# A first gather pass whose first 32 tiles go to another tile, and 23.6 MB of zeroing issued at another place

## The edit

GpSimd gathers the first 32 tiles of the pass into `X`, the node-feature tile, after `asrc_made` (a point early in the softmax), and after these 16 tiles into the ring. TensorE takes the first two turns from `X`, with its two turns written out in place of a loop, and the ring from the third turn on. GpSimd refills a ring slot as before, when the quad that used it is done; the first such refill is of tile 48 and waits for tiles 32 to 35. SyncE issues the zeroing after `wgt_made`, directly ahead of the first loads of `x_old`. Two semaphores are folded into `const`.

```diff
@@ sync engine @@
-            sp.wait_ge(sem("zero_made"), 1)
+            sp.wait_ge(sem("const"), 11)
             sp.wait_ge(sem("w0_loaded"), 16 * 6)
+            km = rounds(sp)
...
+            sp.wait_ge(sem("x_kept"), 16)
+            sp.wait_ge(sem("handed"), HANDED["wgt_made"])
             for n in range(HALF):
                 row = zeros[:, :] if n else bias_row
                 sp.dma_start(part_d[n].rearrange("(p b) f -> p b f", p=P), row.unsqueeze(1).to_broadcast([P, BLOCKS + 1, D])) \
                     .then_inc(sem("parts_zeroed"), 16)
             for (width, c), v in zip(CONVS, more_d):
                 sp.dma_start(v.rearrange("(p b) (c f) -> p (b c) f", p=P, f=D), zeros[:, :].unsqueeze(1).to_broadcast([P, width * BLOCKS, D])) \
                     .then_inc(sem("more_zeroed"), 16)
-            km = rounds(sp)
...
-            sp.wait_ge(sem("x_kept"), 16)
-            sp.wait_ge(sem("handed"), HANDED["wgt_made"])
             with sp.Fori(0, km) as k:
...
                 for u in range(2):
                     load_x(0, u, u)
@@ gpsimd @@
+            for u in range(2):
+                pool.wait_ge(sem(f"group_stored{u}"), 8 * GROUPS)
+            pool.wait_ge(sem("x_kept"), 16)
+            pool.wait_ge(sem("cols_done"), 10)
+            pool.sem_inc(sem("turn"), 1)
+            pool.wait_ge(sem("handed"), HANDED["asrc_made"])
+            for t in range(LAG * TURN):
+                pool.indirect_dma_start(X[:, t * P:(t + 1) * P], None, tab[0][:, :],
+                                        bass.IndirectOffsetOnAxis(SRC[:, t:t + 1], 0)).then_inc(sem("ahead_in"), 16)
...
-                    for t in range(T):
-                        if t == 0 or t % QUAD == 0 and t >= SLOTS:
-                            pool.wait_ge(sem("mm_done"), kq + max((t - SLOTS) // QUAD + 1, 0) + 1)
+                    ahead = LAG * TURN if p == 0 else 0
+                    for t in range(ahead, T):
+                        if t == ahead or t % QUAD == 0 and t >= ahead + SLOTS:
+                            filled = (t - SLOTS) // QUAD + 1 if t > ahead else 0
+                            pool.wait_ge(sem("mm_done"), kq + filled + 1)
                             pool.sem_inc(sem("turn"), 1)
@@ tensor engine @@
-                    def tile(g, s, e, slot, landed, end):
-                        if e % 2 == 0:
+                    def tile(g, s, e, slot, landed, end, ahead=None):
+                        if e % 2 == 0 and ahead is None:
                             pe.wait_ge(sem(f"pair_in{slot // 2}"), landed)
+                        if ahead == 0:
+                            pe.wait_ge(sem("ahead_in"), 16 * LAG * TURN)
...
-                            ins = mm(PS[:, s, ch * QWIN:(ch + 1) * QWIN], ring[:, slot, ch * P:(ch + 1) * P], hot, start=e == 0 and ch == 0, stop=e == end, skip_group_check=True)
+                            rows = ring[:, slot, ch * P:(ch + 1) * P] if ahead is None else X[:, ahead * P:(ahead + 1) * P]
+                            ins = mm(PS[:, s, ch * QWIN:(ch + 1) * QWIN], rows, hot, start=e == 0 and ch == 0, stop=e == end, skip_group_check=True)
```

More of the change, by code:

```diff
@@ L407, in block_cols2, with turns @@
             return v[:, :, bass.ds(b * P, P)]
-        def turns(eng, turn):
-            with eng.Fori(0, LAG) as i:
-                turn(i, None, 0, 0)
+        def turns(eng, turn, apart=False):
+            if apart:
+                for i in range(LAG):
+                    turn(i, None, 0, 0)
+            else:
+                with eng.Fori(0, LAG) as i:
+                    turn(i, None, 0, 0)
             pairs = (TURNS - LAG) // 2
@@ L624, in _ @@
             sp.wait_ge(sem("handed"), HANDED["wgt_made"])
+            for n in range(HALF):
+                row = zeros[:, :] if n else bias_row
+                sp.dma_start(part_d[n].rearrange("(p b) f -> p b f", p=P), row.unsqueeze(1).to_broadcast([P, BLOCKS + 1, D])) \
+                    .then_inc(sem("parts_zeroed"), 16)
+            for (width, c), v in zip(CONVS, more_d):
+                sp.dma_start(v.rearrange("(p b) (c f) -> p (b c) f", p=P, f=D), zeros[:, :].unsqueeze(1).to_broadcast([P, width * BLOCKS, D])) \
+                    .then_inc(sem("more_zeroed"), 16)
             with sp.Fori(0, km) as k:
@@ L842, in _ @@
             pool.memset(ones[:, :], 1.0).then_inc(sem("const"), 1)
-            pool.memset(zeros[:, :], 0.0).then_inc(sem("zero_made"), 1)
+            pool.memset(zeros[:, :], 0.0).then_inc(sem("const"), 1)
             pool.memset(before[:, :], 0.0).then_inc(sem("ident0"), 1)
@@ L870, in _ @@
             pool.wait_ge(sem("aed_made"), RB)
-            pool.iota(OFFS, [[-SPAN_COLS, SPANS]], base=0, channel_multiplier=0, allow_small_or_imprecise_dtypes=True).then_inc(sem("span_iota"), 1)
+            pool.iota(OFFS, [[-SPAN_COLS, SPANS]], base=0, channel_multiplier=0, allow_small_or_imprecise_dtypes=True).then_inc(sem("const"), 1)
             pool.iota(iota_pairs.rearrange("p (h d) -> p h d", d=SPAN), [[1, BLOCKS], [BLOCKS, SPAN]], base=0, channel_multiplier=0,
-                      allow_small_or_imprecise_dtypes=True).then_inc(sem("span_iota"), 1)
-            pool.iota(iota_low, [[1, P]], base=0, channel_multiplier=0, allow_small_or_imprecise_dtypes=True).then_inc(sem("span_iota"), 1)
+                      allow_small_or_imprecise_dtypes=True).then_inc(sem("const"), 1)
+            pool.iota(iota_low, [[1, P]], base=0, channel_multiplier=0, allow_small_or_imprecise_dtypes=True).then_inc(sem("const"), 1)
+            for u in range(2):
[7 more added lines that the diff above has]
+                                        bass.IndirectOffsetOnAxis(SRC[:, t:t + 1], 0)).then_inc(sem("ahead_in"), 16)
             def gather(p):
@@ L1075, in hots @@
                 hot(i, 4)
-            act.wait_ge(sem("const"), 10)
+            act.wait_ge(sem("const"), 11)
             act.wait_ge(sem("handed"), HANDED["quads_rel"])
@@ L1083, in _ @@
             nc.scalar.activation(alpha, alpha, ACT.Exp).then_inc(sem("exp_out"), 1)
-            act.wait_ge(sem("zero_made"), 1)
+            act.wait_ge(sem("const"), 11)
             act.wait_ge(sem("turned"), TURNED["weights_tr"])
@@ L1257, in _ @@
             link = Chain(dve, "dve_step")
-            dve.wait_ge(sem("const"), 10)
+            dve.wait_ge(sem("const"), 11)
             dve.sem_inc(sem("e8_out"), 2)
@@ L1634, in _ @@
             every = ones[:, 0:1]
-            dve.wait_ge(sem("span_iota"), 3)
+            dve.wait_ge(sem("const"), 14)
             link(vec.tensor_copy(ones_h[:, :], ones[:, :]))
@@ L2117, in _ @@
             pe.sem_inc(sem("unit_mm"), 1)
-            pe.wait_ge(sem("const"), 10)
+            pe.wait_ge(sem("const"), 11)
             pe.wait_ge(sem("rows_loaded"), 64)
@@ L2236, in sums, with landed @@
                     pe.sem_inc(sem("turn"), 1)
-                    def tile(g, s, e, slot, landed, end):
-                        if e % 2 == 0:
+                    def landed(j, i):
+                        per, first = 32 * TURNS + 16 * (j < 2), 32 * (TURNS - LAG) + 16 * (j < 2)
+                        earlier = k * first if p == 0 else km * first + pe.snap(km * (ORD[p] - 1) + k) * per
+                        return earlier + i * 32 + 32
+                    def tile(g, s, e, slot, landed, end, ahead=None):
+                        if e % 2 == 0 and ahead is None:
                             pe.wait_ge(sem(f"pair_in{slot // 2}"), landed)
+                        if ahead == 0:
+                            pe.wait_ge(sem("ahead_in"), 16 * LAG * TURN)
                         if e == 0:
@@ L2254, in turn @@
                         for j in range(TURN):
-                            tile(4 * i + j // QUAD, j // QUAD, j % QUAD, j, kr * (32 * TURNS + 16 * (j < 2)) + i * 32 + 32, QUAD - 1)
+                            tile(4 * i + j // QUAD, j // QUAD, j % QUAD, j, None if p == 0 and b is None else landed(j, i if p else b), QUAD - 1,
+                                 TURN * i + j if p == 0 and b is None else None)
                             if b is not None:
@@ L2260, in turn @@
                                 span(pe.snap(k * EARLY + PER_TURN * i + x), SPAN_SLOT[x])
-                    turns(pe, turn)
-                    tile(QUADS - 1, 0, 0, 0, (kr + 1) * (32 * TURNS + 16), 0)
+                    turns(pe, turn, apart=p == 0)
+                    tile(QUADS - 1, 0, 0, 0, landed(0, TURNS - LAG if p == 0 else TURNS) - 16, 0)
                     added = pe.snap(kq + QUADS + CREDIT)
```

## What the kernel has to compute

```python
x = x + L0(relu(layernorm(x)), ...)   # then L1, L2, L3 in the same manner
def L0(x, src, dst, edge_attr, W, W_edge, att_src, att_dst, att_edge, bias):
    h = x @ W
    alpha = leaky_relu((h @ att_src)[src] + (h @ att_dst)[dst] + (edge_attr @ W_edge) @ att_edge, 0.2)
    ex = exp(alpha - segment_max(alpha, dst)[dst])
    w = ex / (segment_sum(ex, dst)[dst] + 1e-16)
    return segment_sum(h[src] * w[:, None], dst) + bias
```

## The kernel as it stood

| what | us |
|---|---|
| median of three runs | 6191.01 |
| the profiled execution, its time | 6176.92 |
| the profiled execution, its span | 6175.3 |
| gathers of the first pass: 16 start between | 167.3 and 186.3 |
| and the other 609 between | 417.6 and 1196.8 |
| first matmul of the pass | 414.5 |

### Profiler output for the unedited kernel

The page is one execution under the profiler, slowest core; times in us unless marked ns, Lnnn a source line. Parts: engine busy times, 40 slices in busy tenths (PEclk is TensorE's granted clock), DMA queues, the critical chain, the costliest instruction groups (busy, mean ns, idle before and its releaser), DMA issues.

```text
span 6175.3 us, 92205 instructions
## 1 busy us (share of the span) xinstructions
PE 4390.3 (71%) x24138; PEld 3382.6 (55%) x24138; DVE 2751.4 (45%) x8958; ACT 1123.8 (18%) x2098; POOL 4066.0 (66%) x3645
## 2 busy tenths in 40 slices
PE   2437777766666664699999897888878888744444
PEld 1326555544444442697887675666656666533333
DVE  6677777677777776532223652222212222122222
ACT  1622222222222221110001341111110000100000
POOL 3127777578888886473334556777757777677777
PEclk6556777666666766799999997888976666655555
DMA  5463333256665666673435784444444444322222
GB/s 142 130 193 93 94 93 93 84 98 101 101 103 97 103 99 123 199 221 121 123 122 162 242 289 143 158 155 156 157 131 128 131 131 127 111 58 59 59 59 57
DMA packets 603283, 779.04 MB, mean 126 GB/s; under 512 B 89530, under 2 KB 501458, under 8 KB 592258
## 3 DMA queue, kind: packets, MB, share of 16 engines
q1 hardware_dynamic: 366644, 437.53, 22.7%
q0 software_dynamic: 190256, 287.00, 22.1%
q10 hardware_dynamic: 46224, 52.61, 2.5%
HBM read 533.32 MB, written 243.79 MB: 126 GB/s over the span
## 4 chain that ended last, share of the span: by engine, by line
PE 35%; POOL 19%; issue 17%; DMA 12%; DVE 12%; DVEq 2%; ACT 2%; SPq 0%; ACTq 0%; POOLq 0%
POOL ring L895 17%; PE PS L2369 11%; PE PS L2246 6%; PE PS L2282 4%; PE PS L2220 3%; DMA ring<-tab_l3c,SRC 3%; DMA part<-ring,cur 3%; DVE ACC_B L1670 2%; DMA ring<-tab_l3a,SRC 2%; PE PS L2307 2%; PE PS L2506 2%; POOL part L914 2%; DMA ring<-tab_l3b,SRC 2%; DMA SCR<-hi_d 1%; DVE SCR L1764 1%
## 5 line engine op out<-in xcount | busy, mean ns | idle before, releaser
L2246 PE MATMUL PS<-QSEL,ring 128*128 128x64 f32 x7500 | 1455.5, 346 | 789.9 <-DMA ring<-tab_l3c,SRC 333.7
L2246 PEld LDWEIGHTS PS<-QSEL,ring 128*128 128x128 f32 x7500 | 1355.9, 256 | 1068.3 <-issue 523.7
L914 POOL DMA_INDIRECT part<-ring,cur x625 | 996.5, 1594 | 237.8 <-issue 158.4
L895 POOL DMA_INDIRECT ring<-tab_l,SRC x625 | 609.3, 975 | 421.3 <-PE PS L2248 239.5
L895 POOL DMA_INDIRECT ring<-tab_l3b,SRC x625 | 599.5, 959 | 227.3 <-issue 217.0
L895 POOL DMA_INDIRECT ring<-tab_l3a,SRC x625 | 600.2, 960 | 214.7 <-issue 194.9
L895 POOL DMA_INDIRECT ring<-tab_l3c,SRC x625 | 593.3, 949 | 217.7 <-issue 197.6
L2220 PE MATMUL PS<-ACC_B 128*128 128x320 f16 x2568 | 580.1, 389 | 79.5 <-DVE ACC_B L1670 77.6
L1704 DVE TENSOR_TENSOR ACC_B<-ACC_B,PS 128x128 f32 (+1 forms) x314 | 80.0, 255 | 1136.6 <-PE PS L2246 1136.6
L2307 PE MATMUL PS<-SCR,SEL 128*32 128x128 f32 x1250 | 271.6, 398 | 422.6 <-DVE SCR L1745 422.6
L2282 PE MATMUL PS<-XM,SCR 128*128 128x512 f32 x960 | 557.8, 713 | 0.0
(11 more groups left out here) (484 smaller groups left out, 6769.2 us busy)
## 6 DMA issues: line engine op xcount, KB each, us to landing
ring<-pairs_d SPq DMA_DIRECT2D x60, 1280.0 KB
pairs_d<-ACC_B ACTq DMA_DIRECT2D x320, 160.0 KB
SCR<-pairs_d SPq DMA_DIRECT2D x40, 1280.0 KB
tab_l3a<-SCR SPq DMA_DIRECT2D x40, 1024.0 KB, 4.4
tab_l3b<-SCR SPq DMA_DIRECT2D x40, 1024.0 KB
SCR<-in_src SPq DMA_DIRECT2D x125, 320.0 KB, 3.5
ACC_A<-pairs_d SPq DMA_DIRECT2D x20, 1280.0 KB
tab_l3c<-SCR SPq DMA_DIRECT2D x40, 512.0 KB
```

What stands on the lines that cost most here:

```text
L895: pool.indirect_dma_start(ring[:, slot, 0:width], None, tab[p][:, :], bass.IndirectOffsetOnAxis(SRC[:, t:t + 1], 0)).then_inc(sem(f"pair_i ...
L914: pool.indirect_dma_start(part_d[j][:, :], bass.IndirectOffsetOnAxis(cur[:, s:s + 1], 0), ring[:, s, 0:D], None, compute_op=ALU.add).then_ ...
L2246: ins = mm(PS[:, s, ch * QWIN:(ch + 1) * QWIN], ring[:, slot, ch * P:(ch + 1) * P], hot, start=e == 0 and ch == 0, stop=e == end, skip_gro ...
```

## Timing with the edit

The edit hardly moved the run time (+0.38%).

| | before | with the change |
|---|---|---|
| median, us (8 runs each) | 6189.45 (6177.7 to 6197.08) | 6210.62 (6206.7 to 6221.24) |
| ratio | | 1.0038, 95% interval 1.0027 to 1.0049 |
| the profiled execution, its time and its span, us | 6176.92, 6175.3 | 6207.25, 6205.6 |
| last gather of the first pass starts, us | 1196.8 | 1220.6 |

The change makes the kernel slower by 0.38%, and the first pass ends 23.8 us later. The rest of the 30.3 us between the two profiled spans arises behind the pass. The profiled execution of the kernel before (6176.92 us) is faster than all eight timed ones.

What follows compares the result with a forecast made beforehand. Bound: GpSimd's gather issuing, 1.28 us a tile. Resuming at 502 us with 565 tiles left, the pass ends at 1225 against 1197, a loss of about 28, taken as 25: 6216 us, 6192 to 6238 in 8 of 10 cases.

Steps and rivals of the forecast that it cites:

- What bounds the pass: First pass: GpSimd's issuing of gathers is the bound, 1.28 us a tile; only 9.1 us of gaps are waits for TensorE.
- The stall: First pass: old features land near 491 us, VectorE needs them at 457.2, so it stalls about 34 us, TensorE with it.
- the same 84 us: SyncE's queue: the zeroing, from 319.7 to about 403 us before, takes as long when issued at 399.8.
- the 8 us: Added to the zeroing's time: its sharing with span stores and gathers, an estimate of some 8 us.
- The rival of the prediction: Old features' loads do not queue behind the zeroing; only the 5-tile lead stays, 6185 us; chance within 0.3% was 0.29.
- The resumption: First pass: GpSimd stops at 60 tiles, goes on at 502 us, some 11 us after the features, with 565 tiles left.
- a computed 28: End of the first pass: 1225 us against 1197 before, a loss of about 28 us.
- a small part had been allowed: After the stall: TensorE finishes quad 11 sooner, a few us may come back, so 25 us loss was taken.
- The 41 us that were not gained: Softmax: issuing of 32 tiles at 1.28 us, 41 us, moves to where GpSimd is idle; not counted as the gain.
- the lead 5 tiles: Ring's first refill waits for quad 8, at 452.6 us: GpSimd has 48 tiles against 43 before, about 6 us.
- held up nothing beside the softmax: Zeroing in its old place, 319.7 to about 403 us, delayed nothing, since the softmax needs no DMA.

## Review

### Why the kernel got slower, and why the prediction held

**The main cause is the order in which SyncE issues.** The change issues the zeroing directly ahead of the first two 64 KB loads of the old node features. It is 23.9 MB in eight transfers (five of 2,624 KB, two of 2,560 and one of 5,120, with 1,024 bytes to the KB; the 23.6 MB of the title is a little low). VectorE had those features in time before; now it waits 28.8 us for them, with TensorE behind it, and GpSimd, whose ring of 16 slots is full, behind TensorE. With only these two loads put ahead of the zeroing, and all else of the change kept, the ratio to the kernel before is 1.0003 (0.9994 to 1.0013) in place of 1.0038 (1.0027 to 1.0049), and the last gather of the pass starts 21.5 us earlier. With only the zeroing moved, and no tile gathered ahead into X, the loss is there all the same: 1.0054 (1.0039 to 1.0070).

**What bounds the pass.** The prediction took GpSimd's issuing, 1.28 us a tile, as the bound, and counted tiles gathered at given moments. That held: behind the stall the changed kernel gathers its last 565 tiles from 498.2 to 1220.6 us, 722.4 / 564 = 1.28 us a tile.

**The stall.** It was forecast that the zeroing takes the same 84 us when it is issued at 399.8 us, some 8 us more by sharing, so that the features land near 491 and VectorE stalls 34 us. It was issued at 397.3, and VectorE had the features at 488.6, 91 us later. So the 8 us, which the prediction called an estimate and took from no row, were about right. VectorE waited 28.8 us, 5.2 less than forecast: the features came 2.4 us earlier than 491, and VectorE was ready for them at 459.8 us, 2.6 later than the 457.2 that was assumed. The rival of the prediction, that the loads are served beside the zeroing (6185 us), did not come.

Most of the wait is ahead of the DMA queue. SyncE's own issuing of the zeroing takes from 397.3 to 476.5 us, and the loads leave SyncE only at 476.7; from there to the landing it is 11.9 us, where the median of this line's loads up to 520 us is 2.5. The Trainium skill, in "DMA: Bandwidth & Descriptors", section "Queues, rings and completion order", says that on each DMA engine the descriptors of one ring are consumed in order. The trace can bear that out for the last 11.9 us alone, and does not tell waiting in a ring from sharing the DMA engines there. The prediction spoke of SyncE's queue and did not tell these two parts apart. All issues of the zeroing but the first hold SyncE for 7.6 to 20.8 us each; why, no run shows, nor whether another engine's queue would have spared the loads the wait.

**The resumption.** GpSimd was to stop at 60 tiles and to go on when TensorE is done with quad 11 (a quad is four tiles that VectorE adds as one), some 11 us behind the features, at 502 us, and to end the pass at 1225. It stopped at 60, went on 9.7 us behind them, at 498.2, and the last gather started at 1220.6. The loss at the end of the pass is 23.8 us against a computed 28; GpSimd went on 3.8 us earlier than computed, and this is nearly all of the difference: 2.4 us because the features came earlier (the zeroing was issued at 397.3, not at 399.8), the rest because the quads behind the stall were quicker, for which a small part had been allowed. By the medians the loss is 21.2 us, forecast were 25.

**The 41 us that were not gained.** Issuing 32 tiles ahead takes 41 us out of the pass, but the ring has 16 slots still, and its first refill waits for tiles 32 to 35. The prediction gave the lead 5 tiles, about 6 us: it took the slots as free when VectorE adds quad 8, at 452.6 us before. With the zeroing put back in its old place, and the tiles still gathered into X, GpSimd stood still for 48.8 us with 48 tiles gathered, its lead was 9 tiles, and the pass ended 8.3 us earlier; the time, 0.9994 (0.9985 to 1.0003), is not told apart from no gain. The size of this term was off, and the forecast did not suffer, since at the stall GpSimd stands at 60 tiles both with the 32 tiles ahead and with none. What frees the slots is TensorE's last matmul of the quad, not VectorE's adding: with the zeroing in its old place GpSimd went on at 447.3 us, and VectorE added quad 8 at 450.1. In the time that TensorE and VectorE need for tiles 0 to 35, about 1.0 us a tile, GpSimd of the kernel before issues 23 tiles at 1.28; the lead is 32 less these 23, 9 tiles.

**What the prediction left out.** The zeroing's traffic itself slows the first turns, whatever the order. With the loads ahead of the zeroing, quads 0 to 8 take 36.5 us, and in the changed kernel 36.7; with the zeroing back in the softmax, 32.2. The passes end at 1199.1 us with the loads first and at 1188.5 with the zeroing back. In the profiles that is 10.6 us (1.0 of it a later first matmul), about what the lead is worth; the intervals of the two ratios (1.0003 and 0.9994) overlap, so the timed runs leave its size open. In the changed kernel most of this falls into the wait for the features. With the loads first, the only waits for a transfer that the trace shows from 405 to 500 us are two of ScalarE for its span stores, 6.5 us in all; TensorE waits for no gather there. Whether these two waits make up the whole was not tried.

**What held of the old place.** The prediction said that the zeroing held up nothing beside the softmax. From the first of its repeated steps on XM (the buffer that holds X) to the weights VectorE takes 65.6 us with the zeroing beside it (333.5 to 399.1, the kernel before) and 65.7 with only the zeroing moved away (331.3 to 397.0).

### What to carry to other kernels

A bulk transfer that nothing waits for still has a place in a queue: before moving it, look at what stands behind it in the same engine's program, and put the small loads that the next stage needs first. Tiles gathered ahead of a pass gain only what the stage consumes faster than the bound engine supplies; if the ring behind them stays the same size and its refill waits for the ahead tiles to be used, the bound engine stands still in the meantime. Here the DMA engines were saturated for some 80 us in a stage with no transfers on its path, and it cost that stage nothing (65.6 against 65.7 us); that is a reason to leave such work there.

### What the runs showed of the hardware that was not expected

GpSimd's issue of a gather took longer while VectorE ran its softmax. GpSimd's timeline of the changed kernel, at both edges of that stretch:

```profile
331.74 0.95 POOL L888 DMA_INDIRECT XM<-tab_l,SRC  x1 [0.30 <-issue]
...
336.15 1.41 POOL L888 DMA_INDIRECT XM<-tab_l,SRC  x1 [0.30 <-issue]
...
356.64 1.40 POOL L888 DMA_INDIRECT XM<-tab_l,SRC  x1 [0.30 <-issue]
358.34 0.94 POOL L888 DMA_INDIRECT XM<-tab_l,SRC  x1 [0.30 <-issue]
```

The same kernel's instructions on the tile XM (duration in ns, least, median and most; first and last start in us):

```profile
L1565 DVE SCALAR_TENSOR_TENSOR XM<-XM,ACC_A x16: 824/825/870, 331.0 to 355.7; 125x640 f32<-125x640 f32 x16
L1571 DVE TENSOR_TENSOR ACC_A<-ACC_A,XM x16: 811/818/824, 332.5 to 357.5; 125x640 f32<-125x640 f32 x16
```

From 334 to 358 us, while VectorE alternates between these two operations on fp32 tensors in SBUF, an issue takes 1.40 us. The four issues before 333 us take 0.94 to 1.00, the first one behind 358 us 0.94; later in the softmax single issues take up to 1.81. VectorE pays nothing that shows: the same operations took medians of 824 and 818 ns before, with GpSimd idle. The Trainium skill, in "GPSIMD Engine Reference", section "1. Specifications", says that GpSimd's SBUF interfaces are shared with VectorE and contend with its instructions of two SBUF inputs; the trace agrees by these 0.46 us an issue, from 334 us on. The issue at 331.74 us took 0.95 beside the first two such operations, so the trace does not show which part of the alternation costs the time. The load on the DMA engines is not the cause: with the zeroing back beside the softmax their share from 334 to 358 us is 1.07, against 0.15 in the changed kernel, and an issue takes 1.40 us in both. Here it cost nothing, as the 48 tiles were gathered by 398 us, ahead of the pass.
